# Latent attention in a two-layer decoder: rotary additions moved from GpSimd to the vector engine, value results copied one unit later

### What does this kernel compute?

```python
kv_c = kv @ W_kvc
q_c = q @ W_dq
q_nope = (q_c @ W_uq).reshape(b, lq, H, HD).transpose(0, 2, 1, 3)
q_rope = (q_c @ W_qr).reshape(b, lq, H, R).transpose(0, 2, 1, 3)
k_nope = (kv_c @ W_uk).reshape(b, lk, H, HD)
v = (kv_c @ W_uv).reshape(b, lk, H, HD)
k_rope = kv_c @ W_kr
q_rope = _rope(q_rope, lq)      # [x1*cos - x2*sin, x1*sin + x2*cos]
k_rope = _rope(k_rope, lk)
scores = (einsum('bhqd,bhkd->bhqk', q_nope, k_nope) + einsum('bhqr,bkr->bhqk', q_rope, k_rope)) * scale
scores = where(good[:, None, :, :], scores, NEG)    # a band of keys by segment
attn = softmax(scores, axis=-1)
out = einsum('bhqk,bkhd->bqhd', attn, v).reshape(b, lq, H * HD)
return out @ W_o
```

### What does the change do?

The vector engine does the rotary additions itself, two instructions for each half, in units 2 and 5 of a pair; GpSimd keeps the copies of the weights. The copy of a value result moves from the even unit in which the values are taken to the odd unit behind it.

```diff
--- before.py
+++ after.py
@@ -1232,6 +1232,13 @@
                                   bank[c % 2][:, :].rearrange("p (r n) -> p r n", r=2),
                                   bcast((cos_t, sin_t)[w], 2), ALU.mult).then_inc(S["e_dv"], 1)
 
+            def add(p, par, n):
+                c = slice(n * 512, (n + 1) * 512)
+                dve.wait_ge(S["e_dv"], 4 * p + 2 * n + 2)
+                dve.tensor_tensor(QA[par][0:KVC, c], ropeT[n][0][0:KVC, :], ropeT[n][1][0:KVC, :], ALU.add)
+                dve.tensor_tensor(QB[par][KVC:P, c], ropeT[n][0][KVC:P, :], ropeT[n][1][KVC:P, :],
+                                  ALU.add).then_inc(S["e_sum"], 1)
+
             def unit_max(n, u):
                 dve.wait_ge(S["e_s"], n + 1)
                 dve.memset(spare[:, u % 4:u % 4 + 1], 0.0)
@@ -1252,6 +1259,8 @@
 
             for c in (0, 1, 3, 4):
                 rope(0, 0, c, None)
+                if c in (1, 4):
+                    add(0, 0, c // 3)
             dve.wait_ge(S["k_pool"], 3 * NT + 2)
             unit_max(0, 0)
 
@@ -1266,10 +1275,12 @@
                     if look or u < 7:
                         unit_max(n + 1, (u + 1) % 8)
                     norm(n, u)
-                    if u % 2 == 0 and not (first and u == 0):
+                    if u % 2 == 1 and not (first and u == 1):
                         out_evac(4 * p + u // 2 - 1, (u // 2 + 3) % 4)
                     if look and u in (0, 1, 3, 4):
                         rope(p + 1, 1 - par, u, 2 * p + u // 3 + 1)
+                    if look and u in (2, 5):
+                        add(p + 1, 1 - par, u // 3)
 
             e_loop(dve, body)
             out_evac(4 * PAIRS - 1, 3)
@@ -1302,29 +1313,12 @@
                 pool.tensor_copy(wE[par][:, 2, :], aW[:, ds(p, 1), :].rearrange("p a n -> p (a n)")).then_inc(S["e_w"], 1)
                 pool.wait_ge(S["e_w"], p + 1)
 
-            def add(p, par, n):
-                c = slice(n * 512, (n + 1) * 512)
-                pool.wait_ge(S["e_dv"], 4 * p + 2 * n + 2)
-
-                pool.tensor_tensor(QA[par][0:KVC, c], ropeT[n][0][0:KVC, :], ropeT[n][1][0:KVC, :],
-                                   ALU.add).then_inc(S["e_half"], 1)
-                pool.wait_ge(S["e_half"], 2 * p + n + 1)
-                pool.tensor_tensor(QB[par][KVC:P, c], ropeT[n][0][KVC:P, :], ropeT[n][1][KVC:P, :],
-                                   ALU.add).then_inc(S["e_sum"], 1)
-                pool.wait_ge(S["e_sum"], 2 * p + n + 1)
-
             pool.wait_ge(S["f_as"], 2)
             weights(0, 0)
             weights(1, 1)
-            add(0, 0, 0)
-            add(0, 0, 1)
             with pool.Fori(0, PAIRS // 2 - 1) as r:
                 for x in range(2):
-                    add(2 * r + 1 + x, 1 - x, 0)
-                    add(2 * r + 1 + x, 1 - x, 1)
                     weights(2 * r + 2 + x, x)
-            add(PAIRS - 1, 1, 0)
-            add(PAIRS - 1, 1, 1)
```

### Where does the old version spend its time?

How to read it: one execution, slowest core, us unless ns; L and a number is a source line. 1 busy time by engine, 2 the same in 40 slices (tenths; PEclk the granted TensorE clock), 3 DMA queues, 4 the chain that set the end, 5 groups by cost and what they waited for, 6 DMA issues and landing times.

```text
span 968.8 us, 14796 instructions
## 1 busy us (share of the span) xinstructions
PE 892.6 (92%) x5024; PEld 593.0 (61%) x5024; DVE 579.1 (60%) x1836; ACT 423.9 (44%) x1050; POOL 113.9 (12%) x177
## 2 busy tenths in 40 slices
PE   6899998795899999999999999998888888999996
PEld 4455554373467778777777778855555555685553
DVE  4587878477744444544554452128777777546765
ACT  2467666335421444444444440027566666413221
POOL 1000000021003800000000000122222222020001
PEclk9999999797899999999999999999999999999997
DMA  9500000000200100001010000020000000000000
GB/s 320 203 1 2 1 1 2 33 23 1 88 0 1 33 17 17 32 16 32 16 32 16 16 1 1 1 108 1 1 1 0 0 0 0 2 0 1 6 16 22
DMA packets 8493, 25.82 MB, mean 27 GB/s; under 512 B 1825, under 2 KB 4257, under 8 KB 7457
## 3 DMA queue, kind: packets, MB, share of 16 engines
q1 hardware_dynamic: 8448, 25.23, 7.5%
HBM read 24.18 MB, written 1.05 MB: 26 GB/s over the span
## 4 chain that ended last, share of the span: by engine, by line
PE 81%; DVE 11%; issue 4%; ACT 1%; DMA 1%; POOL 0%; SPq 0%; DVEq 0%; POOLq 0%; ACTq 0%
PE bank L917 11%; PE bank L1354 7%; PE bank L490 7%; PE bank L923 6%; PE bank L963 6%; PE bank L520 3%; PE bank L464 3%; PE bank L1130 3%; PE bank L1154 3%; PE bank L865 3%; PE bank L1147 3%; PE bank L955 3%; PE bank L941 3%; PE bank L1118 3%; PE bank L1138 2%
## 5 line engine op out<-in xcount | busy, mean ns | idle before, releaser
L917 PE MATMUL bank<-xT,wD 128*128 128x512 f32 x256 | 120.1, 593 | 1.1 <-ACT att L1006 1.1
L293 POOL TENSOR_SCALAR vareps<-mv 128x1 f32<-128x1 f32 x48 | 13.4, 279 | 705.9 <-DVE mv L275 617.1
L1013 ACT ACTIVATE E<-E,nmax 128x128 f32<-128x128 f32 (+1 forms) x128 | 57.1, 447 | 77.4 <-DVE nmax L1049 77.4
L628 ACT ACTIVATE att<-bank 128x1024 f32<-128x1024 f32 x64 | 65.5, 1023 | 56.3 <-PE bank L490 56.3
L1066 DVE COPY big<-bank 128x256 f32 (+1 forms) x64 | 27.2, 424 | 103.5 <-PE bank L956 103.3
L642 DVE TENSOR_REDUCE rope_t<-bank 128x4 f32<-128x1024 f32 x64 | 78.1, 1222 | 13.2 <-PE bank L482 13.2
L1354 PE MATMUL bank<-big,xT 128*128 128x512 f32 x160 | 72.6, 597 | 0.0
L302 ACT COPY xT<-bank 128x256 f32<-128x256 f32 x32 | 11.9, 372 | 126.9 <-PE bank L248 126.9
L917 PEld LDWEIGHTS bank<-xT,wD 128*128 128x128 f32 x256 | 46.3, 191 | 34.3 <-issue 31.5
L1130 PE MATMUL bank<-keys,att 128*128 128x256 f32 x256 | 66.9, 385 | 0.3 <-DVE nmax L1240 0.2
L1029 ACT COPY PT<-bank 128x384 f32<-128x384 f32 x64 | 30.5, 477 | 78.3 <-PE bank L947 78.3
(11 more groups left out here) (219 smaller groups left out, 1855.9 us busy)
## 6 DMA issues: line engine op xcount, KB each, us to landing
wD<-in_wD SPq DMA_DIRECT2D x16, 384.0 KB, 3.1
big<-in_wF SPq DMA_DIRECT2D x1, 2560.0 KB, 8.8
big<-in_woE SPq DMA_DIRECT2D x1, 2048.0 KB, 18.4
woD<-in_woD SPq DMA_DIRECT2D x1, 2048.0 KB, 8.2
xT<-in_xT SPq DMA_DIRECT2D x1, 1024.0 KB, 4.8
keys<-in_wqk SPq DMA_DIRECT2D x1, 1024.0 KB, 6.8
woD<-in_ctxtok SPq DMA_DIRECT2D x2, 512.0 KB, 9.1
big<-in_ctxT SPq DMA_DIRECT2D x1, 1024.0 KB, 9.7
```

Of the source, the lines that this page charges most:

```text
L628: act.activation(et(r, kt)[:, pair * 1024:(pair + 1) * 1024], bank2[2][:, :], ACT.Exp).then_inc(S["a_ex"], 1)
L917: ins = pe.matmul(bk[:, :], wD[par][:, c % 2, k, :], xT[:, k, (c // 2) * 512:(c // 2) * 512 + 512], start=(k == 0), stop=(k == KD - 1))
L1013: ins = act.activation(E2[b % 2][:, c], E2[b % 2][:, c], ACT.Exp, scale=-1.0, bias=nmax[:, b, s:s + 1], accum_out=sums[:, b, s:s + 1])
```

### How long did it take before?

| | |
|---|---|
| time, median of 3 runs | 971.74 us (971.22 to 972.29) |
| the profiled execution: its time, its span | 971.82 us, 968.8 us |
| PE busy over the span | 892.6 us (92%) |
| DVE busy | 579.1 us (60%) |
| ACT busy | 423.9 us (44%) |
| POOL busy | 113.9 us (12%) |
| first scores of the loop of stage E, last turn | 654.44 us, 834.55 us |
| from 740 to 760 us: PE, DVE, ACT, POOL busy | 17.23, 15.10, 12.77, 5.69 us of 20 |

### What happened to the run time?

Faster: a run takes 2.6% less time than it did.

The changed kernel takes 945.61 us (942.91 to 946.11), the kernel before 971.48 us in the runs beside it: ratio 0.9739, interval 0.97 to 0.9778, some 25.9 us less. The forecast was 954 us, 949 to 961.

The account below looks back on a forecast made before the run. The prediction took TensorE as the busier engine in cross-attention, idle when the vector engine's normalised units are late. Removing 18 of 21.7 us of waits gave 954 us, 949 to 961 eight times in ten.

Parts of the forecast that it names:

- held-up scalings: Cross-attention stage: GpSimd's rotary additions stretch a normalisation's two scaling instructions from 0.62 to 2.02 us, 16 times, 22.4 us of vector-engine time.
- the wait for value results: Cross-attention stage: the vector engine copies each value result right after TensorE makes it, standing 23.5 us in 110 us.
- The turn that starts 1.75 us late: TensorE's next turn after a normalisation slowed by a GpSimd addition, claimed about twice a pair, 16 times in all.
- As much as the stall it replaces: Vector engine, cross-attention: its own additions cost about 1.36 us per addition pair, 16 x 1.36 = 21.8 us.
- the removed waiting makes room: Vector engine, cross-attention: the 23.5 us of waiting for value results make room for its 21.8 us of additions.
- the term of 21.7 us: TensorE's turns waiting for normalisations, 13.2 us in 110 us, carried over 181 us of stage: the most to win.
- the 3.7 us of idle time: Part of the 21.7 us of TensorE waits left at the unit carrying a copy and an addition; 18 us taken.

### Why the forecast had the direction and missed the size

**The main cause is the place of the copy.** With the copy of a value result moved one unit later and nothing else changed, the kernel took 949.15 us against 970.83 us before, 21.7 us less; with the additions moved to the vector engine and nothing else changed, it took 973.4 us, 2.6 us more. In the old order the vector engine met the copy in the very unit in which TensorE was making the value result. It stood for it (23.5 us in 110 us of the trace), and the next rotary product, maximum and normalisation started only when TensorE had finished. TensorE meanwhile had a turn, a score and a chunk left, about 2.3 us (0.44 to 0.59, 0.86 and 0.86 us in the chain), and then wanted the normalised unit. The vector engine was thrown back level with TensorE at each copy and could never work ahead. Moved one unit, the copy finds its result ready (idle before it: 0.0 us), and a normalised unit lies ready before its turn: 0.95 us in unit 2 of a pair, 0.24 us in unit 3. The length of the vector engine's wait is not its price: with no rotary additions on any engine and the copy in its old place, it stood 35.1 us for value results in 110 us, and the kernel was 6.4 us faster than before.

**Faster: right, and the copy was named, but second.** The forecast put GpSimd's additions first, at 16 x 1.4 = 22.4 us of held-up scalings, and the wait for value results second. The stalls were seen correctly: scalings of 2.02 us against 0.62 us, and other GpSimd additions that nothing depended on brought back 2.07 us. What failed here is the step from the vector engine's lost time to the kernel's. With no additions on any engine, the old order took 963.23 us against 969.63 us: all of the stalls were worth 6.4 us there, not 22. The forecast took the turn that starts 1.75 us late to come about twice a pair. The slow scalings do, but a turn waits 1.75 us once a pair, five times in the 110 us; behind the other stall, here that of unit 2, the trace before shows no idle time of TensorE's matmuls:

```profile
733.82 1.42 DVE L1250 TENSOR_SCALAR csg<-csg,rec 128x256 f32<-128x256 f32 x1
...
735.29 0.66 PE L1138 MATMUL bank<-ident,csg 128*128 128x128 f32 x4
```

Without the additions the wait of 1.75 us is down to 0.36 us, and in its place the values wait 0.55 us a pair for ScalarE's copy. With the copy moved, additions on GpSimd cost 0.53 us a pair (21.28 against 20.75 us), because the head start takes up most of a stall.

**"As much as the stall it replaces": true, and in the old order useless.** An addition pair takes 1.36 us and the stall 1.4 us. In the old order, where the vector engine had no head start, its own additions cost even more than GpSimd's stalls: 24.43 us a pair against 23.89, and 22.99 without either. The forecast's reason why the additions would be free, that the removed waiting makes room, was right for both parts together: with the copy moved, the pair takes 20.75 us with the vector engine's additions and 20.75 us without any. The two parts of the change therefore don't add up: the additions on the vector engine lose 2.6 us alone and win some 3.5 us behind the moved copy (949.15 to 945.61 us by the medians; the intervals of these two overlap, and it is the periods of 21.28 and 20.75 us that carry it). The room is not large either: two more additions in unit 2 made a pair 1.27 us longer for 1.37 us of work, and the kernel 8.9 us slower.

**The size: the term of 21.7 us was no ceiling.** The forecast took TensorE's waits in 110 us, 13.2 us, scaled them to 181 us of stage, called 21.7 us the most there is to win and took 18 of it. Measured were 25.9 us. The spans of the profiled executions, 24.6 us apart, can be laid out: six pairs of the loop took 143.26 us before and 123.61 us after, 19.65 us less; from the first chunk of the last projected pair to the output projection 36.40 and 31.31 us, 5.09 us less; the rest came out 0.14 us longer. The scaling was not at fault. Over the whole stage, 654 to 835 us, the trace before shows 20.4 us of such waits, even a little less than 21.7:

```profile
PE bank L1138 <- DVE E L1250: 15.4, 15, 1.8
PE bank L1138 <- DVE csg L1250: 5.0, 9, 0.6
```

The step that failed is to take the idle time that the rows show for the whole loss. A row of TensorE counts a group of scores as busy for 1.03 us, while the chain shows the next instruction starting 0.86 us behind it; so each wait is shown some 0.16 us shorter than the loss, about 3.8 us in these 24 waits. And one pair of the profiled execution before, 25.38 us against about 23.89 us, lost 1.5 us under a lower granted clock. Against both stand 3.1 us in which the values of the changed kernel wait for ScalarE in this stage. That gives 20.4 + 3.8 + 1.5 - 3.1 = 22.6 us, an estimate, of the 24.0 us by which the output projection came earlier; the remaining 1.4 us stay open. The second miss is the 3.7 us of idle time that the forecast kept for the unit that carries both a copy and an addition: its turn, at 753.43 us after the change, doesn't wait.

**What bounds the stage now** is TensorE's own sequence: leaving the additions out altogether gave 946.21 us, no gain. Its remaining 2.6 us of waits in 110 us are for ScalarE's copies, and are the same without the additions. Whether the copy could have been placed better still was not tried.

### What carries over to other kernels?

When an engine collects a result that another engine is producing in the same step, it is put back level with the producer at each step and loses its head start; collect it one step later, if the buffer stays free, before looking at what else the engine does. A stall of an engine is worth what it adds to the chain, and that depends on the head start: the same two stalls of 1.4 us cost 0.90 us a pair in one order (23.89 to 22.99 us) and 0.53 us in the other. Idle time shown in a trace is not a ceiling for the gain: here its rows gave 21.7 us, and 25.9 us were won. Parts of a change that share a path should be timed in all combinations, since one that loses alone (973.4 us) can be a gain beside the other.

### What did the runs show of the hardware?

A GpSimd addition of 64x512 from SBUF holds the vector engine's f32 scalings from SBUF to SBUF, with related data or not: the pair went from 0.62 to 2.02 us and, with unrelated operands, to 2.07 us, while GpSimd's instruction kept its 1.26 to 1.28 us. The Trainium skill, page "SBUF — State Buffer", section "Who interferes with whom", says that an instruction such as these scalings (`tensor_scalar`), in a mode that uses two ports, shares a pair of ports with GpSimd, and that whichever comes second is blocked for the whole instruction of the other; these rows agree with the blocking, and no run here shows the mode. The block also works the other way: GpSimd's weight copies, 0.40 and 0.30 us alone, took 0.96 and 0.75 us where they met the vector engine's additions (with the additions moved and the copy not).

In the profiled execution before, the granted clock fell to 0.50 (1.2 of 2.4 GHz) from 696 to 699 us; TensorE had just waited 1.75 us for a held-up normalisation. Scores that take 1.03 us took 1.91 us there. In stage E of the changed kernel's profile, and of the six experiments, it stayed at 1.00 between 655 and 810 us. Waits of the same 1.75 us, as that at 744.92 us, were followed by no fall. One fall in one profile doesn't show its cause.
